# Causal mask of a fused decoder layer's attention: from TensorE's accumulation to VectorE, with a changed order on TensorE

## The chip, the cores and the metric

The kernel runs on one core of a Trainium2 chip. The metric is the device time in microseconds (us), from launch to the last output. TensorE is called PE here, its weight loads PEld, VectorE DVE, ScalarE ACT, GpSimd POOL, and SP is the engine that issues most DMAs.

## What is computed

A decoder layer with post-norm: a linear attention with rotary embedding, a causal cross-attention over the context (16 heads of 64, sequence 1024, batch 4), and a mixture feed-forward. The change touches the second part alone:

```python
scores = einsum('bhqd,bhkd->bhqk', q, k) * SCALE
scores = where(k_index > q_index, -inf, scores)     # causal
weights = exp(scores - max) / sum
out = einsum('bhqk,bhkd->bhqd', weights, v)
```

## The kernel before

The layer runs as four stages, one behind the other: keys and values, projections, attention, feed-forward. The attention stage handles 64 heads (4 batches by 16), one per period. Each engine has its program written out by hand, with semaphores between them.

**Two passes over the scores.** A softmax needs the row maxima first. The maxima pass computes q times k with queries on the partitions (`maxima` on PE, the matmul at L980), and DVE reduces each piece to a column of maxima (`maxima` on DVE, L1073). A head has 12 such pieces (`m_pieces`) of 256 to 512 columns, 4736 columns in all; eight of them hold a diagonal block of 128 columns. There a second matmul (L983) adds the mask in PSUM: the identity times a 128x128 tile of 0 and -1e30. After the twelfth piece `join_maxima` (L1080) reduces the column pairs, PE transposes the result (`transposed_maxima`, L991, called T here) and DVE writes it as a row with `shift_row` (L1088). A DMA puts that row under q, so that the second pass gets the scores with the maximum already taken off.

The scores pass computes the transposed scores, keys on the partitions, as two accumulated matmuls (`scores`, L1001 and L1005), again 12 pieces of 256 to 512 columns (`s_pieces`), three for each of four p. In each p the pieces x = 0 and x = 2 hold a diagonal block, and a third matmul (L1007) adds the mask there. ACT then takes the exponential (L930) of each piece. When the three pieces of a p are done, ACT copies the 1152 columns to float16 (`at_w_hi`, L934), and POOL subtracts to get the rest (`at_w_lo`, L949).

**Values.** PE multiplies both halves with the values: for each of 36 block pairs a matmul of 195 columns with `at_w_hi` (L1028) and one of 130 with `at_w_lo` (L1030), three pairs in each step. They run three p later than the scores (`LAG`). DVE sums the parts of the output (`sum_parts`, L1101, four per head) and divides (`normalise`, L1110 and L1113).

**Order.** A period has four p of three steps x each. In the step (p, x) PE issues: the scores of its own head, the maxima piece of a head one or two ahead, then three value pairs of an older (head, p). At (2, 0) the value pairs and T come between the scores and the maxima. DVE goes through the same steps in its own fixed order; an instruction that waits there holds up all behind it.

**Buffers.** Maxima pieces have two PSUM banks (`ps_m`): a piece's matmul waits until the piece two before it is reduced (`m_read`). Score pieces have two (`ps_s`): a piece's matmul waits until the exponential of the piece two before is done (`w_full_ready`). ACT's copy of a p waits for the p's three exponentials, and ACT takes the next p's pieces only after the copy.

The functions that the change touches, and what calls them:

Of the kernel before, what the change touches and what calls it, by code (L numbers as in the profile page):

```python
# [28 lines left out]
P = 128  # L29
# [725 lines left out]
def stage_attention(nc, sems, ident, q_hi_d, q_lo_d, k_hi_d, k_lo_d, v_parts_d, x1, attn, ahead):  # L755

    with ExitStack() as stage:
# [19 lines left out]
        mask_q = c.sb("at_mask_q", [P, P], BF16)  # L777
        mask_k = c.sb("at_mask_k", [P, P], BF16)
# [16 lines left out]
        m_ready, m_read, m_done = c.sem("at_m_ready"), c.sem("at_m_read"), c.sem("at_m_done")  # L795
        s_ready, w_full_ready = c.sem("at_s_ready"), c.sem("at_w_full_ready")
# [39 lines left out]
        with nc.Block() as block:  # L836
            @block.sync
            def _(sp):
# [42 lines left out]
                def first_rows_ahead():  # L881
# [3 lines left out]
                    sp.dma_start(ahead.x2_rows[:, 0, :].rearrange("p (h d) -> p h d", h=H),  # L885
# [37 lines left out]
            def _(act):  # L923
                def weights(n, p):

                    act.wait_ge(w_lo_ready, n * STEPS + p + 1)
                    for x, (j, _, first, last, at) in enumerate(s_pieces[p]):
# [16 lines left out]
            def _(pool):  # L944
# [15 lines left out]
                pool.affine_select(out=mask_q[:, :], in_=mask_q[:, :], pattern=[[-1, P]], compare_op=ALU.is_ge,  # L960
                                   fill=MASKED, base=0, channel_multiplier=1).then_inc(consts, 1)
# [5 lines left out]
            def _(pe):  # L967
                def maxima(h, slot):
# [7 lines left out]
                    if slot == 2 * EACH + 2 and not (h is first_head or h is second_head):  # L976
                        pe.wait_ge(o_final, n - 1)
                    out, at = ps_m[(u * M_SLOTS + slot) % 2], i * P - first
                    diagonal = 0 <= at < last - first
                    mm = pe.matmul(out[:, 0:last - first], q_split[:, a, i * P:(i + 1) * P],  # L980
                                   k_twice[:, a, first:last], start=True, stop=not diagonal)
                    if diagonal:
                        mm = pe.matmul(out[:, at:at + P], ident16[:, :], mask_q[:, :], start=False, stop=True)  # L983
                    mm.then_inc(m_ready, 1)

                def transposed_maxima(h):
# [5 lines left out]
                                 ).then_inc(m_ready, 1)  # L992

                def scores(h, p, x):
# [20 lines left out]
                def values(h, p, third):  # L1015
# [3 lines left out]
                    for i, j in units[len(units) * third // EACH:len(units) * (third + 1) // EACH]:  # L1019
# [8 lines left out]
                        pe.matmul(o_tile(i, VCOLS), w_hi[:, p, at:at + P], v_parts[:, u, j, :],  # L1028
                                  start=opens, stop=False, skip_group_check=True)
                        mm = pe.matmul(o_tile(i, VLESS), w_lo[:, p, at:at + P], v_parts[:, u, j, 0:VLESS],  # L1030
# [6 lines left out]
                def period(h, before2, before, after, after2, after3):  # L1037
                    for p in range(STEPS):
                        late = (h, p - LAG) if p >= LAG else (before, p - LAG + STEPS) if before else None
                        soon = after if p < 2 else after2  # L1040
                        for x in range(EACH):
                            scores(h, p, x)
                            if p == 2 and x == 0:
                                if late:
                                    values(*late, x)
                                if after:
                                    transposed_maxima(after)
                            if soon:
                                maxima(soon, (p + 2) % STEPS * EACH + x)
                            if late and not (p == 2 and x == 0):  # L1050
# [15 lines left out]
            def _(dve):  # L1066
                def maxima(h, slot):
                    n, a, u, _, _ = h
                    i, x, first, last = m_pieces[slot]
                    if slot == 0 and not (h is first_head or h is second_head):  # L1070
                        dve.wait_ge(m_done, n - 1)
                    dve.wait_ge(m_ready, n * M_SLOTS + slot + 1)
                    dve.tensor_reduce(mx2[:, u, i, x:x + 1],  # L1073
                                      ps_m[(u * M_SLOTS + slot) % 2][:, 0:min(last, (i + 1) * P) - first],
                                      AX_X, ALU.max).then_inc(m_read, 1)
# [6 lines left out]
                def shift_row(h):  # L1082

                    n, a, u, _, turn2 = h
                    dve.wait_ge(m_ready, n * M_SLOTS + M_SLOTS)
# [30 lines left out]
                def period(h, before2, before, after, after2, after3):  # L1116
                    for x in range(EACH):
                        if after:
                            maxima(after, 2 * EACH + x)
# [467 lines left out]
```

## Time and profile before

| | us |
|---|---|
| median of 3 runs | 3343.41 |
| lowest, highest | 3342.08, 3344.5 |
| the profiled execution, its own time | 3339.53 |
| its span from first to last instruction | 3337.8 |
| attention stage in that span, first maxima matmul to the end of the values | about 1613 to 2530 |

Of the span PE is busy 95%, DVE 59%, POOL 41% and ACT 33%. Rows of the trace name a line, the operation, its output and input tiles, and the shape. In rows of the order of time the first number is the start in us from the start of the span, the second the duration in us. Matmuls are pipelined: a row's duration holds the way through the array, so what a matmul costs PE is read from one start to the next.

### The profile page before, as it was taken

What the parts mean: (1) busy time and instruction counts of PE and PEld (TensorE: products, weight loads), DVE (VectorE), ACT (ScalarE), POOL (GpSimd) and SP (SyncE); (2) the same over time, 40 slices, a digit from 0 to 9 for tenths busy, and PEclk for the clock granted to TensorE, in tenths of its full rate; (3) what the DMA queues carried; (4) which work ended last, traced back from release to release, by engine and by line L of the source; (5) the groups of instructions that cost most, each with busy time, mean ns of one, the idle gap of its engine ahead of it and who ended that gap; (6) DMA issues with size and microseconds to landing.
All of it is one profiled execution on the core that took longest, in us unless ns stands there. A gap on an engine that the chain in (4) does not pass through costs nothing. (4 is left out here: it accounts for less than half of the span.)

```text
span 3337.8 us, 56498 instructions
## 1 busy us (share of the span) xinstructions
PE 3165.9 (95%) x19456; PEld 2625.0 (79%) x19456; DVE 1969.9 (59%) x3292; ACT 1103.4 (33%) x1697; POOL 1373.8 (41%) x685
## 2 busy tenths in 40 slices
PE   6999999995999999999699999999997999999997
PEld 4888888874888888888477777777775888888886
DVE  4555555453333333333566666666664888888887
ACT  3322222223212212212377777777772000000000
POOL 2654555441223223222366666666663222222221
PEclk9999999996999999999799999999998999999998
DMA  6655545544333333332666666666677111111110
GB/s 213 217 214 214 213 180 208 202 168 157 121 126 113 107 126 113 107 126 89 150 162 161 161 158 159 157 157 158 158 185 288 57 69 63 69 63 69 63 69 38
DMA packets 261890, 469.52 MB, mean 141 GB/s; under 512 B 84048, under 2 KB 150224, under 8 KB 261584
## 3 DMA queue, kind: packets, MB, share of 16 engines
q1 hardware_dynamic: 185632, 400.17, 39.4%
q10 hardware_dynamic: 71600, 51.91, 4.7%
q0 software_dynamic: 4608, 16.78, 1.3%
q8 instruction: 30, 0.49, 0.1%
q14 instruction: 20, 0.16, 0.0%
HBM read 308.75 MB, written 159.78 MB: 140 GB/s over the span
## 5 line engine op out<-in xcount | busy, mean ns | idle before, releaser
L949 POOL TENSOR_TENSOR at_w_lo<-at_w_full,at_w_hi 128x1152 f16<-128x1152 f32 x256 | 609.9, 2382 | 321.6 <-ACT at_w_hi L934 319.7
L1073 DVE TENSOR_REDUCE at_mx<-at_ps_m 128x1 f32<-128x512 f32 (+3 forms) x768 | 419.9, 554 | 243.0 <-PE at_ps_m L983 138.7
L930 ACT ACTIVATE at_w_full<-at_ps_s 128x512 f32<-128x512 f32 (+3 forms) x768 | 372.1, 485 | 279.7 <-PE at_ps_s L1007 185.4
L1028 PE MATMUL at_ps_o<-at_v_parts,at_w_hi 128*128 128x195 bf16 x2304 | 409.5, 248 | 1.4 <-POOL at_w_lo L949 1.4
L1030 PE MATMUL at_ps_o<-at_v_parts,at_w_lo 128*128 128x130 bf16 x2304 | 387.3, 221 | 0.0
L980 PE MATMUL at_ps_m<-at_k_twice,at_q_split 128*128 128x512 f32 (+2 forms) x768 | 309.5, 405 | 24.8 <-DMA at_k_twice<-k_hi_d 21.6
L1001 PE MATMUL at_ps_s<-at_q_split,at_k_twice 128*128 128x512 f32 (+2 forms) x768 | 321.7, 419 | 0.4 <-ACT at_w_full L930 0.2
L71 PE MATMUL pr_ps_q<-pr_xt_hi,pr_w_hi 128*128 128x256 f32 x1024 | 294.1, 287 | 28.9 <-DVE pr_w_lo L718 28.8
L1420 DVE SCALAR_TENSOR_TENSOR ff_vx<-ff_h_x,ff_w 128x1024 bf16<-128x1024 f32 x256 | 315.2, 1231 | 4.5
L934 ACT ACTIVATE at_w_hi<-at_w_full 128x1152 f16<-128x1152 f32 x256 | 298.0, 1164 | 8.1
L72 PE MATMUL pr_ps_q<-pr_xt_lo,pr_w_hi 128*128 128x256 f32 x1024 | 291.5, 285 | 0.0
L73 PE MATMUL pr_ps_q<-pr_xt_hi,pr_w_lo 128*128 128x256 f32 x1024 | 291.4, 285 | 0.0
L1005 PE MATMUL at_ps_s<-at_q_shift,at_k_rest 128*128 128x512 f32 (+2 forms) x768 | 262.7, 342 | 1.7 <-DMA at_k_rest<-k_lo_d 1.7
L94 POOL TENSOR_TENSOR ff_mv<-ff_mv,ff_minus_half 128x1 f32<-128x1 f32 x64 | 94.2, 1472 | 395.3 <-DVE ff_mv L85 395.3
L1028 PEld LDWEIGHTS at_ps_o<-at_v_parts,at_w_hi 128*128 128x128 f16 x2304 | 225.7, 98 | 23.9 <-issue 8.8
L71 PE MATMUL pr_ps_o<-pr_w_hi,pr_y_hi 128*128 128x512 f32 x512 | 206.6, 404 | 32.3 <-DVE pr_y_lo L694 32.3
L1030 PEld LDWEIGHTS at_ps_o<-at_v_parts,at_w_lo 128*128 128x128 f16 x2304 | 225.2, 98 | 0.0
L71 PE MATMUL kv_ps_k<-kv_w_hi,kv_xt_hi 128*128 128x512 f32 x512 | 201.3, 393 | 23.6 <-DVE kv_w_lo L385 22.6
L71 PEld LDWEIGHTS pr_ps_q<-pr_xt_hi,pr_w_hi 128*128 128x128 f32 x1024 | 198.1, 193 | 31.0 <-issue 16.0
L71 PE MATMUL kv_ps_v<-kv_w_hi,kv_xt_hi 128*128 128x512 f32 x512 | 200.7, 392 | 8.8 <-DVE kv_w_lo L385 8.7
L71 PE MATMUL ff_ps_h<-ff_w_hi,ff_x2t_hi 128*128 128x512 f32 x512 | 204.0, 398 | 3.9 <-DVE ff_x2t_lo L1404 3.9
L73 PE MATMUL pr_ps_o<-pr_w_hi,pr_y_lo 128*128 128x512 f32 x512 | 205.2, 401 | 0.0
(153 smaller groups left out, 7325.1 us busy)
## 6 DMA issues: line engine op xcount, KB each, us to landing
at_k_twice<-k_hi_d SPq DMA_DIRECT2D x128, 256.0 KB, 5.4
v_parts_d<-kv_cv_parts SPq DMA_DIRECT2D x32, 780.0 KB, 6.8
at_v_parts<-v_parts_d SPq DMA_DIRECT2D x64, 390.0 KB, 3.2
kv_xt_raw<-in_x_t SPq DMA_DIRECT2D x32, 512.0 KB, 5.8
kv_w_raw<-in_ctx_t SPq DMA_DIRECT2D x32, 512.0 KB, 6.8
kv_w_raw<-in_ctx_v SPq DMA_DIRECT2D x32, 512.0 KB, 6.8
k_hi_d<-kv_ck_hi SPq DMA_DIRECT2D x32, 512.0 KB, 2.8
k_lo_d<-kv_ck_lo SPq DMA_DIRECT2D x32, 512.0 KB, 3.0
```

What stands on the lines that cost most here:

```text
L71: pe.matmul(out, lhs_hi, rhs_hi, start=first, stop=False)
L72: pe.matmul(out, lhs_hi, rhs_lo, start=False, stop=False)
L73: return pe.matmul(out, lhs_lo, rhs_hi, start=False, stop=last)
L930: act.activation(w_full[:, p, at + start:at + last], ps_s[slot % 2][:, start - first:last - first], ACT.Exp, scale=DH ** -0.5).then_inc(w_ ...
L934: act.activation(w_hi[:, p, :], w_full[:, p, :], ACT.Copy).then_inc(w_hi_ready, 1)
L949: pool.tensor_tensor(w_lo[:, p, :], w_full[:, p, :], w_hi[:, p, :], ALU.subtract).then_inc(w_lo_ready, 1)
L980: mm = pe.matmul(out[:, 0:last - first], q_split[:, a, i * P:(i + 1) * P], k_twice[:, a, first:last], start=True, stop=not diagonal)
L1001: pe.matmul(out, k_twice[:, a, keys], q_split[:, a, first:last], start=True, stop=False)
L1028: pe.matmul(o_tile(i, VCOLS), w_hi[:, p, at:at + P], v_parts[:, u, j, :], start=opens, stop=False, skip_group_check=True)
L1030: mm = pe.matmul(o_tile(i, VLESS), w_lo[:, p, at:at + P], v_parts[:, u, j, 0:VLESS], start=False, stop=j == min(i, TPB // 2), skip_group_c ...
L1073: dve.tensor_reduce(mx2[:, u, i, x:x + 1], ps_m[(u * M_SLOTS + slot) % 2][:, 0:min(last, (i + 1) * P) - first], AX_X, ALU.max).then_inc(m_ ...
L1420: dve.scalar_tensor_tensor(out=product, in0=h, scalar=0.0, in1=w2[:, k, :], op0=ALU.max, op1=ALU.mult, accum_out=logits[:, k:k + 1]).then_ ...
```

## The change

- **Scores pass.** The mask matmul L1007 is gone; the second matmul closes the group and raises `s_ready`. A new DVE step `mask_scores` waits for it and adds the float32 tile `mask_k` to the 128 diagonal columns of the PSUM bank, in place. ACT waits for this (`s_masked`) on the pieces with a diagonal, and for `s_ready` on the others.
- **Maxima pass.** The mask matmul L983 is gone. On the eight pieces with a diagonal DVE runs `tensor_tensor_reduce`: it adds `mask_q`, now 512 float32 columns of which the last 128 hold the triangle, and takes the maximum in one instruction, which also writes the sum as bfloat16 to a scratch tile `masked` of two buffers. Ahead of it stands a semaphore increment (`gate`) that carries its waits.
- **PE order in a step.** Maxima piece, then scores, then T where there is one, then the value pairs. In a pair `at_w_lo` (130 columns) now comes first and `at_w_hi` (195) second.
- **DVE order.** `mask_scores` stands behind the maxima piece in each step with a diagonal; `sum_parts` 1, 2 and 3 now follow `shift_row`: one in (2, 1), two after (2, 2).
- T has a semaphore of its own (`t_ready`).
- To make room, one of three row buffers of the feed-forward stage moves from a tile that is kept to one of that stage.

```diff
-        mask_q = c.sb("at_mask_q", [P, P], BF16)
-        mask_k = c.sb("at_mask_k", [P, P], BF16)
+        mask_q = c.sb("at_mask_q", [P, BANK])
+        masked = c.sb("at_masked", [P, 2, BANK], BF16)
+        gate = c.sem("at_gate")
+        mask_k = c.sb("at_mask_k", [P, P])
+        s_masked = c.sem("at_s_masked")
...
-                        act.wait_ge(s_ready, n * S_SLOTS + slot + 1)
+                        if part == 0:
+                            act.wait_ge(s_masked, n * STEPS * 2 + p * 2 + (1 if x == 0 else 2))
+                        else:
+                            act.wait_ge(s_ready, n * S_SLOTS + slot + 1)
...
                     mm = pe.matmul(out[:, 0:last - first], q_split[:, a, i * P:(i + 1) * P],
-                                   k_twice[:, a, first:last], start=True, stop=not diagonal)
-                    if diagonal:
-                        mm = pe.matmul(out[:, at:at + P], ident16[:, :], mask_q[:, :], start=False, stop=True)
+                                   k_twice[:, a, first:last], start=True, stop=True)
...
-                    mm = pe.matmul(out, k_rest[:, u, keys], q_shift[:, u, first:last], start=False, stop=part > 0)
-                    if part == 0:
-                        mm = pe.matmul(ps_s[slot % 2][:, j * P - first:(j + 1) * P - first], ident16[:, :],
-                                       mask_k[:, :], start=False, stop=True)
-                    mm.then_inc(s_ready, 1)
+                    pe.matmul(out, k_rest[:, u, keys], q_shift[:, u, first:last], start=False, stop=True
+                              ).then_inc(s_ready, 1)
...
                         for x in range(EACH):
-                            scores(h, p, x)
-                            if p == 2 and x == 0:
-                                if late:
-                                    values(*late, x)
-                                if after:
-                                    transposed_maxima(after)
                             if soon:
                                 maxima(soon, (p + 2) % STEPS * EACH + x)
-                            if late and not (p == 2 and x == 0):
+                            scores(h, p, x)
+                            if p == 2 and x == 0 and after:
+                                transposed_maxima(after)
+                            if late:
                                 values(*late, x)
...
+                    if last > i * P:
+                        dve.wait_ge(m_read, n * M_SLOTS + slot + 1)
+                        dve.sem_inc(gate, 1)
+                        dve.tensor_tensor_reduce(masked[:, (u * M_SLOTS + slot) % 2, 0:width], found, mask_q[:, BANK - width:BANK], 1.0, -3.0e38,
+                                                 ALU.add, ALU.max, mx2[:, u, i, x:x + 1]).then_inc(m_read, 1)
+                    else:
+                        dve.tensor_reduce(mx2[:, u, i, x:x + 1], found, AX_X, ALU.max).then_inc(m_read, 1)
+
+                def mask_scores(h, p, x):
...
+                    if part == 0:
+                        dve.wait_ge(s_ready, h[0] * S_SLOTS + slot + 1)
+                        diagonal = ps_s[slot % 2][:, j * P - first:(j + 1) * P - first]
+                        dve.tensor_tensor(diagonal, diagonal, mask_k[:, :], ALU.add).then_inc(s_masked, 1)
...
                     if after:
                         join_maxima(after)
-                    if before:
-                        sum_parts(before, 1)
-                    if after:
                         shift_row(after)
                     for x in range(EACH):
                         if after2:
                             maxima(after2, x)
-                        if x < 2 and before:
-                            sum_parts(before, 2 + x)
+                        mask_scores(h, 2, x)
+                        if x > 0 and before:
+                            sum_parts(before, x)
+                    if before:
+                        sum_parts(before, 3)
```

## Rows read from the trace of the kernel before

**Rows 1.** Stretch, us; busy of PE, PEld, DVE, ACT, POOL (instructions); PE clock, DMA.
```profile
1634.50:2508.50 874.00, 872.19 (x7737) 694.58 (x7738) 595.37 (x1236) 627.97 (x993) 591.26 (x249) 1.00 0.65 161
```

**Rows 2.** Timeline, PE: the transpose T of the second head and of the last.
```profile
1634.52 0.27 PE L991 MATMUL at_ps_m<-ident,at_mx 128*8 128x128 f32 x1 [0.50 <-DVE at_mx L1080]
...
2508.56 0.27 PE L991 MATMUL at_ps_m<-ident,at_mx 128*8 128x128 f32 x1
```

**Rows 3.** Timeline, PE, parts of the steps (2, 0) and (2, 1) of one head.
```profile
2000.12 0.28 PE L1005 MATMUL at_ps_s<-at_q_shift,at_k_rest 128*128 128x256 f32 x1
2000.24 0.23 PE L1007 MATMUL at_ps_s<-at_mask_k,at_ident 128*128 128x128 bf16 x1
...
2000.94 0.50 PE L980 MATMUL at_ps_m<-at_k_twice,at_q_split 128*128 128x512 f32 x1
2001.27 0.40 PE L1001 MATMUL at_ps_s<-at_q_split,at_k_twice 128*128 128x512 f32 x1
2001.51 0.40 PE L1005 MATMUL at_ps_s<-at_q_shift,at_k_rest 128*128 128x512 f32 x1
...
2002.28 0.22 PE L1030 MATMUL at_ps_o<-at_v_parts,at_w_lo 128*128 128x130 bf16 x1
2002.33 0.25 PE L1028 MATMUL at_ps_o<-at_v_parts,at_w_hi 128*128 128x195 bf16 x1
2002.42 0.22 PE L1030 MATMUL at_ps_o<-at_v_parts,at_w_lo 128*128 128x130 bf16 x1
2002.44 0.42 PE L1001 MATMUL at_ps_s<-at_q_split,at_k_twice 128*128 128x384 f32 x1
2002.70 0.34 PE L1005 MATMUL at_ps_s<-at_q_shift,at_k_rest 128*128 128x384 f32 x1
2002.88 0.23 PE L1007 MATMUL at_ps_s<-at_mask_k,at_ident 128*128 128x128 bf16 x1
2002.92 0.36 PE L980 MATMUL at_ps_m<-at_k_twice,at_q_split 128*128 128x256 f32 x1
2003.13 0.23 PE L983 MATMUL at_ps_m<-at_mask_q,at_ident 128*128 128x128 bf16 x1
2003.19 0.25 PE L1028 MATMUL at_ps_o<-at_v_parts,at_w_hi 128*128 128x195 bf16 x1
```

**Rows 4.** Timeline, DVE, attention: four instructions back to back.
```profile
2009.07 0.69 DVE L1113 TENSOR_TENSOR at_o_sum<-at_o_raw,at_ps_m 128x512 f32<-128x512 f32 x1
2009.67 0.42 DVE L1073 TENSOR_REDUCE at_mx<-at_ps_m 128x1 f32<-128x256 f32 x1
2010.01 0.56 DVE L1101 TENSOR_REDUCE at_o_raw<-at_ps_o 128x130 f32<-128x390 f32 x1
2010.48 0.55 DVE L1073 TENSOR_REDUCE at_mx<-at_ps_m 128x1 f32<-128x384 f32 x1
```

**Rows 5.** Groups by line and shape, DVE: shape, count | busy us, mean ns | idle before.
```profile
L1073 DVE TENSOR_REDUCE at_mx<-at_ps_m 128x1 f32<-128x512 f32 x320 | 219.9, 687 | 127.7 <-PE at_ps_m L980 73.9 <-PE at_ps_m L983 52.7 <-issue 0.2
L421 DVE SCALAR_TENSOR_TENSOR kv_acc<-kv_v_rows,kv_rinv,kv_acc 128x1024 f32<-128x1024 f32 x28 | 91.6, 3272 | 22.7 <-POOL kv_rinv L303 22.7
```

**Rows 6.** Timeline, DVE, feed-forward: an instruction with an accumulator; one behind a semaphore increment.
```profile
2749.15 1.22 DVE L1420 SCALAR_TENSOR_TENSOR ff_vx<-ff_h_x,ff_w 128x1024 bf16<-128x1024 f32 x1
2750.30 0.08 DVE L1420 DVE_READ_ACCUMULATOR ff_vx<-ff_h_x,ff_w 128x1 f32 x1
2750.42 1.23 DVE L1420 SCALAR_TENSOR_TENSOR ff_vx<-ff_h_x,ff_w 128x1024 bf16<-128x1024 f32 x1
...
2758.23 0.21 DVE L83 BATCH_NORM_AGGREGATE ff_mv<-ff_stats 128x2 f32<-128x12 f32 x1 [0.16 <-DVEq L82]
```

**Rows 7.** Timeline, ACT, attention: the copy of a p and the exponentials behind it.
```profile
1999.83 1.16 ACT L934 ACTIVATE at_w_hi<-at_w_full 128x1152 f16<-128x1152 f32 x1
2000.90 0.36 ACT L930 ACTIVATE at_w_full<-at_ps_s 128x256 f32<-128x256 f32 x1
2001.94 0.60 ACT L930 ACTIVATE at_w_full<-at_ps_s 128x512 f32<-128x512 f32 x1 [0.68 <-PE at_ps_s L1005]
```

More of the change, by code:

```diff
@@ L926, in weights @@
                     act.wait_ge(w_lo_ready, n * STEPS + p + 1)
-                    for x, (j, _, first, last, at) in enumerate(s_pieces[p]):
+                    for x, (j, part, first, last, at) in enumerate(s_pieces[p]):
                         slot, start = p * EACH + x, max(first, j * P)
-                        act.wait_ge(s_ready, n * S_SLOTS + slot + 1)
+                        if part == 0:
+                            act.wait_ge(s_masked, n * STEPS * 2 + p * 2 + (1 if x == 0 else 2))
+                        else:
+                            act.wait_ge(s_ready, n * S_SLOTS + slot + 1)
                         act.activation(w_full[:, p, at + start:at + last], ps_s[slot % 2][:, start - first:last - first],
@@ L959, in _ @@
                 pool.wait_ge(cleared, 2)
-                pool.affine_select(out=mask_q[:, :], in_=mask_q[:, :], pattern=[[-1, P]], compare_op=ALU.is_ge,
-                                   fill=MASKED, base=0, channel_multiplier=1).then_inc(consts, 1)
+                pool.affine_select(out=mask_q[:, :], in_=mask_q[:, :], pattern=[[-1, BANK]], compare_op=ALU.is_ge,
+                                   fill=MASKED, base=BANK - P, channel_multiplier=1).then_inc(consts, 1)
                 pool.affine_select(out=mask_k[:, :], in_=mask_k[:, :], pattern=[[1, P]], compare_op=ALU.is_ge,
@@ L977, in maxima @@
                         pe.wait_ge(o_final, n - 1)
-                    out, at = ps_m[(u * M_SLOTS + slot) % 2], i * P - first
-                    diagonal = 0 <= at < last - first
+                    out = ps_m[(u * M_SLOTS + slot) % 2]
                     mm = pe.matmul(out[:, 0:last - first], q_split[:, a, i * P:(i + 1) * P],
-                                   k_twice[:, a, first:last], start=True, stop=not diagonal)
-                    if diagonal:
-                        mm = pe.matmul(out[:, at:at + P], ident16[:, :], mask_q[:, :], start=False, stop=True)
+                                   k_twice[:, a, first:last], start=True, stop=True)
                     mm.then_inc(m_ready, 1)
@@ L1027, in values @@
                         at = (0 if j == p else (TPB - p) * P) + (i - j) * P
-                        pe.matmul(o_tile(i, VCOLS), w_hi[:, p, at:at + P], v_parts[:, u, j, :],
+                        pe.matmul(o_tile(i, VLESS), w_lo[:, p, at:at + P], v_parts[:, u, j, 0:VLESS],
                                   start=opens, stop=False, skip_group_check=True)
-                        mm = pe.matmul(o_tile(i, VLESS), w_lo[:, p, at:at + P], v_parts[:, u, j, 0:VLESS],
+                        mm = pe.matmul(o_tile(i, VCOLS), w_hi[:, p, at:at + P], v_parts[:, u, j, :],
                                        start=False, stop=j == min(i, TPB // 2), skip_group_check=True)
@@ L1071, in maxima @@
                         dve.wait_ge(m_done, n - 1)
[L1072 to L1075, printed above, removed]
+                    dve.wait_ge(m_ready, n * len(m_pieces) + slot + 1)
+                    width = min(last, (i + 1) * P) - first
+                    found = ps_m[(u * M_SLOTS + slot) % 2][:, 0:width]
+                    if last > i * P:
[6 more added lines that the diff above has]
+                def mask_scores(h, p, x):
+                    j, part, first, last, _ = s_pieces[p][x]
+                    slot = p * EACH + x
+                    if part == 0:
+                        dve.wait_ge(s_ready, h[0] * S_SLOTS + slot + 1)
+                        diagonal = ps_s[slot % 2][:, j * P - first:(j + 1) * P - first]
+                        dve.tensor_tensor(diagonal, diagonal, mask_k[:, :], ALU.add).then_inc(s_masked, 1)
                 def join_maxima(h):
@@ L1119, in period @@
                             maxima(after, 2 * EACH + x)
+                        mask_scores(h, 0, x)
                         if x == 0 and before2:
@@ L1126, in period @@
                             maxima(after, 3 * EACH + x)
+                        mask_scores(h, 1, x)
                     if after:
                         join_maxima(after)
-                    if before:
-                        sum_parts(before, 1)
-                    if after:
                         shift_row(after)
@@ L1140, in period @@
                             maxima(after2, EACH + x)
+                        mask_scores(h, 3, x)
                 dve.sem_inc(m_read, 2)
```

13 lines of the change are left out of this document (7 added, 6 removed).

## The prediction, made before the changed kernel was built

> **What bounds the kernel now.** I read the page's slices first: in the attention stage PE is full, every other engine has room. The busy times of the steady stretch say it in numbers: PE works 872.2 of 874.0 us at a granted clock of 1.00 (2.4 GHz), DVE 595, ACT 628, POOL 591 [rows 1]. Then the unit: from the T of the second head to that of the last there are 62 periods in 2508.56 - 1634.52 = 874.04 us, so a head costs 14.10 us [rows 2]. Per head DVE is busy 595.4 / 62 = 9.6 us and ACT 10.1. Last, PE's timeline, read start to start, since a matmul's duration holds its way through the array. What PE is spared shortens the stage until another engine is late; the question is how soon DVE is.
>
> **What PE is spared, per head.**
> 1. Eight masks on maxima (L983), each 2003.13 to 2003.19, 0.065 us: 0.52.
> 2. Eight masks on scores (L1007). Each costs more than its columns: from it through a 256-column maxima matmul takes 2002.88 to 2003.13 = 0.25 [rows 3], while a 256-column matmul behind a long one takes 0.12 (2000.12 to 2000.24). So 0.13 for mask and the f32 weight load that so short a matmul can't cover: 1.04.
> 3. Scores now follow the maxima piece, not a value matmul. Behind a value matmul they lose weight-load time: 2002.42 to 2002.70 is 0.28 for 130 and 384 columns, where 0.055 (2002.28 to 2002.33) and 0.18 (2002.70 to 2002.88) would do, 0.045 lost. Behind a long matmul nothing is lost: 512 columns take 0.24 (2001.27 to 2001.51). The maxima piece now has the exposed place, behind a 195-column matmul (0.09 to cover the load, not 0.055): I take half of the loss away, 12 x 0.02 = 0.25, between 0 and 0.5.
> 4. The 512-column piece behind T took 2000.94 to 2001.27 = 0.33; it stands elsewhere now: 0.09.
>
> Sum 1.90 (1.6 to 2.2): PE alone would need 12.2 us a head.
>
> **What DVE gets, per head.** Back to back, DVE starts an instruction about 0.08 before the last one's duration is over: the 0.69 of L1113 costs 0.60, the 0.56 of `sum_parts` 0.47, a 256-column reduction 0.34 [rows 4]. A column costs (0.55 - 0.42) / 128 = 1.02 ns.
> - `mask_scores`, eight: the trace has no DVE add of 128 columns in place in PSUM. L1113, which reads PSUM and SBUF, takes 0.69 for 512 columns beside a busy POOL [rows 4], so 128 take 0.69 - 384 x 1.02 ns = 0.30; start to start 0.22. Bounds 0.2 and 0.4 for the unseen write into PSUM. 8 x 0.22 = 1.76.
> - Masked maxima, eight, in place of reductions with the same columns. Nearest rows: L1420, two f32 streams with an accumulator, costs 1.22 for 1024 columns and then a separate read of 0.08, 1.27 start to start, against 1.14 without the read (1.22 less 0.08) [rows 6]; a plain 512-column reduction takes 0.687 [rows 5]. So +0.10 each, 0.8; below 0 nothing speaks for a gain, since the column rate is the same. The `gate`: behind such an increment an instruction started 0.16 after the one before ended, behind a plain wait 0.04 (2750.30 + 0.08 to 2750.42) [rows 6]. So up to 0.12 each where DVE idles at the wait, nothing where work is queued and the increment is handled meanwhile: 0 to 1.0.
>
> By place, back to back: four plain reductions 2.14 (3 x 0.60, 0.34), eight masked ones 4.27 (0.70 for 512 columns to 0.30 for 128), masks 1.76, `sum_parts` 1.88, `normalise` 0.87, join and shift 0.45: 11.4 us, 12.3 with all gates. That is as long as PE's 12.2, in a fixed order with waits: neither will run full.
>
> **What that queue costs PE.** New wait: ACT's exponential waits for DVE on eight of twelve pieces, and behind it on ACT stands the copy of the p. I walk one period, time 0 at the end of the last maxima piece of (1, 2).
> - PE then does scores (0.24 for 256 columns twice), values 0.43 (three pairs of 0.14), a 512-column piece 0.26, scores 0.24, T: it starts at 1.25 (the piece waits 0.1 for its bank). DVE has masked the piece and the scores and joined by 1.1, waits for T, and has written the row by about 1.8. So DVE begins (2, 0) 0.8 behind its input.
> - From there it is full: 0.60 + 0.22 + 0.70 + 0.47 + 0.43 + 0.22 + 0.47 + 0.47 + 0.60 and the mask of (3, 0), 0.30, ending at 6.25. That is three `sum_parts` and two 512-column pieces in one p, while PE finished those scores at 4.6.
> - Exponential of 384 columns 0.48 (0.36 for 256, 0.60 for 512 [rows 7]), handover 0.03 (2001.51 + 0.40 to 2001.94 [rows 3, 7]): the bank for the scores of (3, 2) comes free at 6.8. PE, which lost 0.2 on the maxima banks, could have had it at 6.2: 0.75 lost in all.
> - In p = 0 `normalise` and a `sum_parts` set DVE back again: the mask of (0, 2) ends at about 11.45. Its exponential 0.28, the copy 1.07 start to start [rows 7], the exponential of (1, 0) 0.48: scores of (1, 2) can start at 13.36, PE was there at 13.1: 0.25 lost.
>
> So 12.2 + 0.1 + 0.75 + 0.25 = 13.3, and 0.1 for four handovers from DVE to ACT that this trace doesn't show: 13.4. The same walk with masked maxima as cheap as the reductions gives 12.95; with all gates and 0.85 for a masked 512-column piece 13.8.
>
> **Costed at nothing.** SP: the shift row must land before the next head's first scores, six steps of 1.1 us later. POOL: 591.3 / 62 = 9.5 of 13.4 us [rows 1]. The larger `mask_q` is filled while the first head's loads run. Feed-forward buffers: the same loads at the same points. The start, 18 pieces, 12 masked, runs on DVE: +1 us.
>
> **The sum.** 62 x (14.10 - 13.4) = 43, less 1: -42. The profiled execution's own 3339.5 becomes 3297.5; it stands 3.9 under the median of 3343.4, so I forecast 3301.
>
> **The rivals.**
> - *DVE keeps up better* (12.95, the accumulator read overlaps, gates vanish): 62 x 1.15 = 71, 3273. For: in (3, x) DVE has little to do. Against: L1420's 0.08 row. Chance 0.19.
> - *PE stays the bound* (12.2): 62 x 1.9 = 118, 3226. Against: DVE's own sum. 0.06.
> - *DVE is the bound, at the upper prices* (in-place PSUM adds at 0.4, every gate exposed): 13.8 to 14.1, 3325 to 3343 and a little above. 0.18.
> - *Slower: the masked maximum streams at two cycles a column.* A head's eight have 2816 columns; at 1.02 ns more each that is 2.9 on DVE, 14.3 to 15.2 in all; at 14.9 a head 62 x 0.8 = 50 more: 3393. It decides from about 0.95 ns more per column, where DVE passes 14.1. For: L421, two f32 streams, took 3272 ns for 1024 columns [rows 5], in a stage where POOL works in SBUF too. Against: L1420, two f32 streams from SBUF, 1.22 us for 1024 [rows 6], and L1113 beside a busy POOL 0.69 for 512 [rows 4]; the new instruction reads one stream from PSUM, as L1113 does. 0.13. The Trainium skill, Vector Engine (DVE) Microarchitecture Reference, Points that are easy to get wrong, says that an instruction of this shape with two non-bf16 SBUF sources runs at half throughput, which would be this rival's 3393; L1420 is such a case here and doesn't show it.
>
> The forecast (3285 to 3320) has 0.44.
>
> **How the numbers follow.** Range 3262 to 3350: the forecast, the better and the upper-price case, 0.81; left out are PE as the bound and the slower case. About 0.2% (7 us) is what a measurement of this kernel can tell from no change. Faster: 0.44 + 0.19 + 0.06 + 0.05 of the upper-price case = 0.74; same: 0.09 of that case; slower: 0.13 + 0.04 = 0.17.
>
> **What would show it.** In the profile after: no L983 and L1007 rows; T to T about 13.4; maxima and scores without lost weight-load time behind each other; DVE over 85% busy in the stretch; PE idle in (3, x) before scores, released by ACT, and ACT idle before that, released by DVE. A masked 512-column maximum near 0.70 and a read of 0.08 behind it; a mask near 0.30. I am wrong if a masked maximum takes 1 us, or if PE is still full. The weakest term is DVE's time between T and (3, 0): each 0.1 on its ten instructions moves a head by up to 1 us.

## The result and the profile after

The median of five runs is 3328.49 us (3324.72 to 3331.36) against 3343.24 (3340.1 to 3344.5) for the kernel before on the same chip: a ratio of 0.9952, interval 0.9935 to 0.9968. The change is worth 14.8 us, where 42 were forecast; 3328.49 lies inside the range and 27 us from the forecast of 3301.

The same stretch as in [rows 1], from the T of the second head to that of the last, busy time of PE, PEld, DVE, ACT and POOL (instructions), then PE's granted clock and DMA:

```profile
1634.50:2494.00 859.50, 829.85 (x6744) 630.55 (x6744) 678.28 (x2232) 615.19 (x996) 592.20 (x249) 1.00 0.66 164
```

PE no longer fills its stretch (829.85 of 859.50, 872.19 of 874.00 before), DVE has risen from 595 to 678, and the clock is at 1.00, 2.4 GHz, in both. The T's of [rows 2] again, of the second head and of the last:

```profile
1637.24 0.27 PE L995 MATMUL at_ps_m<-ident,at_mx 128*8 128x128 f32 x1
...
2494.54 0.27 PE L995 MATMUL at_ps_m<-ident,at_mx 128*8 128x128 f32 x1
```

From the one to the other it is 857.30 / 62 = 13.83 us a head, against 14.10 before and 13.4 forecast. That is 16.7 us less over 62 periods. The rest of the span takes 6.0 us of it away (3327.1 against 3337.8 is 10.7): the second T stands 2.7 us later, and 3.3 more come behind the last one. The first maxima matmul already starts at 1615.82 (1612.98 before), ahead of any work that was changed, and over the kernels below this start lies anywhere from 1610.0 to 1622.0; so I don't charge these 6 us to the change and compare kernels from T to T.

What DVE got, by line and shape (count | busy us, mean ns | idle before):

```profile
L1087 DVE TENSOR_TENSOR at_ps_s<-at_ps_s,at_mask_k 128x128 f32<-128x128 f32 x512 | 149.3, 292 | 47.9 <-PE at_ps_s L1009 47.9
L1076 DVE CUSTOM_DVE_ANT_0 at_masked<-at_ps_m,at_mask_q 128x384 bf16<-128x384 f32 x192 | 106.5, 555 | 27.5 <-PE at_ps_m L986 27.5
L1076 DVE CUSTOM_DVE_ANT_0 at_masked<-at_ps_m,at_mask_q 128x512 bf16<-128x512 f32 x128 | 88.6, 692 | 41.0 <-PE at_ps_m L986 38.7 <-DVE at_mx L1079 0.2
L1076 DVE DVE_READ_ACCUMULATOR2_ANT at_mx<- 128x1 f32 x512 | 42.7, 83 | 0.0
```

A masked maximum of 512 columns takes 692 ns, as a plain reduction did (687 [rows 5]); the read behind it 83 ns; an in-place mask of 128 PSUM columns 292 ns. DVE's prices are the forecast ones (0.70, 0.08, 0.30), and a column costs (692 - 555) / 128 = 1.07 ns, close to the forecast's 1.02.

Where PE waits now is read from its timeline, here for the stretch from one head's (3, 2) to the next head's (2, 1), with the idle time in front of a row in brackets:

```profile
2001.56 0.38 PE L986 MATMUL at_ps_m<-at_k_twice,at_q_split 128*128 128x256 f32 x1
2002.29 0.50 PE L1005 MATMUL at_ps_s<-at_q_split,at_k_twice 128*128 128x512 f32 x1 [0.34 <-ACT at_w_full L937]
2002.62 0.40 PE L1009 MATMUL at_ps_s<-at_q_shift,at_k_rest 128*128 128x512 f32 x1
...
2003.22 0.24 PE L1031 MATMUL at_ps_o<-at_v_parts,at_w_hi 128*128 128x195 bf16 x1
2003.24 0.48 PE L986 MATMUL at_ps_m<-at_k_twice,at_q_split 128*128 128x512 f32 x1
2003.56 0.39 PE L1005 MATMUL at_ps_s<-at_q_split,at_k_twice 128*128 128x512 f32 x1
2003.79 0.40 PE L1009 MATMUL at_ps_s<-at_q_shift,at_k_rest 128*128 128x512 f32 x1
...
2005.44 0.25 PE L1031 MATMUL at_ps_o<-at_v_parts,at_w_hi 128*128 128x195 bf16 x1
2005.63 0.42 PE L986 MATMUL at_ps_m<-at_k_twice,at_q_split 128*128 128x384 f32 x1
2005.89 0.28 PE L1005 MATMUL at_ps_s<-at_q_split,at_k_twice 128*128 128x256 f32 x1
2006.01 0.28 PE L1009 MATMUL at_ps_s<-at_q_shift,at_k_rest 128*128 128x256 f32 x1
...
2006.51 0.36 PE L986 MATMUL at_ps_m<-at_k_twice,at_q_split 128*128 128x256 f32 x1
2006.71 0.34 PE L1005 MATMUL at_ps_s<-at_q_split,at_k_twice 128*128 128x384 f32 x1
...
2008.62 0.42 PE L986 MATMUL at_ps_m<-at_k_twice,at_q_split 128*128 128x384 f32 x1
2008.99 0.38 PE L1005 MATMUL at_ps_s<-at_q_split,at_k_twice 128*128 128x256 f32 x1
2009.21 0.28 PE L1009 MATMUL at_ps_s<-at_q_shift,at_k_rest 128*128 128x256 f32 x1
...
2009.69 0.25 PE L1031 MATMUL at_ps_o<-at_v_parts,at_w_hi 128*128 128x195 bf16 x1
2009.93 0.50 PE L986 MATMUL at_ps_m<-at_k_twice,at_q_split 128*128 128x512 f32 x1
...
2010.50 0.27 PE L995 MATMUL at_ps_m<-ident,at_mx 128*8 128x128 f32 x1
...
2010.95 0.25 PE L1031 MATMUL at_ps_o<-at_v_parts,at_w_hi 128*128 128x195 bf16 x1
2011.37 0.50 PE L986 MATMUL at_ps_m<-at_k_twice,at_q_split 128*128 128x512 f32 x1 [0.17 <-DVE at_minus_max L1100]
```

The idle time in brackets is only part of a stall, since the duration in the row before covers the rest; start to start shows all. A maxima piece behind a value pair starts 0.02 to 0.03 later where nothing holds it (2003.22 to 2003.24). It takes 0.19 at (0, 2) (2005.44 to 2005.63), 0.24 at (2, 0) and 0.42 at (2, 1). Scores start 0.20 behind a 256-column piece (2006.51 to 2006.71) but 0.73 at (3, 2), and the second matmul 0.33 behind the first in place of 0.23. At (1, 2) it is 0.37 and 0.22 in place of 0.26 and 0.12. Summed over seven heads from 1900 us on, as the time beyond the unstalled step of the same kind:

| place | waits for | us a head |
|---|---|---|
| scores of (3, 2) | ACT's exponential of (3, 0), behind DVE's mask | 0.63 |
| scores of (1, 2) | ACT's exponential of (1, 0) | 0.24 |
| maxima piece at (2, 0) | the masked maximum of the piece one step before, (1, 2), which has the same bank, as T takes a turn in the two | 0.22 |
| maxima piece at (2, 1) | `shift_row`, which reads T's bank | 0.26 |
| maxima piece at (0, 2) | `normalise`, which borrows a maxima bank | 0.23 |
| others | | 0.06 |
| sum | | 1.64 |

13.82 - 1.64 = 12.18 is PE's own work. The chain of waits in that head, on DVE's timeline:

```profile
2001.42 0.29 DVE L1087 TENSOR_TENSOR at_ps_s<-at_ps_s,at_mask_k 128x128 f32<-128x128 f32 x1
...
2009.31 0.56 DVE L1076 CUSTOM_DVE_ANT_0 at_masked<-at_ps_m,at_mask_q 128x384 bf16<-128x384 f32 x1 [0.41 <-PE at_ps_m L986]
...
2011.03 0.28 DVE L1100 TENSOR_SCALAR at_minus_max<-at_ps_m 8x128 fp32r<-8x128 f32 x1 [0.88 <-PE at_ps_m L995]
```

The masked maximum starts 0.27 after its matmul's end (2008.62 + 0.42 to 2009.31), and the read of its accumulator behind it ends at 2009.88; the piece of (2, 0) follows at 2009.93. `shift_row` starts 0.26 after T's end (2010.50 + 0.27 to 2011.03) and ends at 2011.31; the piece of (2, 1) follows at 2011.37. The mask of (3, 0) ends at 2001.71, 6.45 us after the end of the last maxima piece of (1, 2) in that period (1994.84 + 0.42), where the walk of the prediction put it at 6.25.

### The profile page after: what moved, and what is told of

It is laid out like the page before. It is cut to its first block and busy times, and to the rows that moved or that the text cites. A ratio compares the mean times of both kernels' runs of the same rounds, so it can differ in the third digit from the quotient of the medians.

```text
span 3327.1 us, 56532 instructions
## 1 busy us (share of the span) xinstructions
PE 3122.6 (94%) x18432; PEld 2559.2 (77%) x18432; DVE 2060.8 (62%) x4316; ACT 1088.5 (33%) x1697; POOL 1372.4 (41%) x685
## 5 line engine op out<-in xcount | busy, mean ns | idle before, releaser
L937 ACT ACTIVATE at_w_full<-at_ps_s 128x512 f32<-128x512 f32 (+3 forms) x768 | 347.0, 485 | 281.5 <-DVE at_ps_s L1087 277.6
L1029 PE MATMUL at_ps_o<-at_v_parts,at_w_lo 128*128 128x130 bf16 x2304 | 395.2, 224 | 1.7 <-POOL at_w_lo L956 1.7
L986 PE MATMUL at_ps_m<-at_k_twice,at_q_split 128*128 128x512 f32 (+2 forms) x768 | 332.5, 435 | 31.2 <-DMA at_k_twice<-k_hi_d 21.9
L1076 DVE CUSTOM_DVE_ANT_0 at_masked<-at_ps_m,at_mask_q 128x384 bf16<-128x384 f32 (+3 forms) x512 | 267.0, 522 | 72.9 <-PE at_ps_m L986 67.7
L1029 PEld LDWEIGHTS at_ps_o<-at_v_parts,at_w_lo 128*128 128x128 f16 x2304 | 208.2, 97 | 128.9 <-issue 117.4
L1005 PE MATMUL at_ps_s<-at_q_split,at_k_twice 128*128 128x512 f32 (+2 forms) x768 | 279.0, 363 | 24.0 <-ACT at_w_full L937 24.0
L72 PE MATMUL pr_ps_o<-pr_w_lo,pr_y_hi 128*128 128x512 f32 x512 | 205.6, 402 | 0.0
```

The source lines that it names most:

```text
L72: pe.matmul(out, lhs_hi, rhs_lo, start=False, stop=False)
L1005: pe.matmul(out, k_twice[:, a, keys], q_split[:, a, first:last], start=True, stop=False)
L1076: dve.tensor_tensor_reduce(masked[:, (u * M_SLOTS + slot) % 2, 0:width], found, mask_q[:, BANK - width:BANK], 1.0, -3.0e38, ALU.add, ALU.m ...
```

## The experiments

Each edit is made on the changed kernel unless it says otherwise. Medians and ratios are against the kernel before on the same chip; a head is from T to T, the mean over the same 62 heads; of h1 and h2 it is the median, with the heads that stop given apart.

| kernel | a head, us | median, us | ratio and interval |
|---|---|---|---|
| the change | 13.83 | 3328.5 | 0.9952 [0.9935, 0.9968] |
| f1_no_masks | 12.83 | 3263.4 | 0.9761 [0.9745, 0.9777] |
| f2_order_only | 14.02 | 3340.4 | 0.9988 [0.9976, 1.0] |
| f3_dve_maxima_only | 13.41 | 3305.4 | 0.9889 [0.9872, 0.9905] |
| f4_dve_scores_only | 13.87 | 3328.7 | 0.9957 [0.994, 0.9973] |
| g1_one_wait | 13.66 | 3320.3 | 0.993 [0.9903, 0.9958] |
| g2_shift_moved | 13.72 | 3322.9 | 0.9938 [0.9918, 0.9959] |
| g3_both_waits | 13.55 | 3317.0 | 0.9919 [0.9892, 0.9946] |
| g4_maxima_both_waits | 13.26 | 3294.2 | 0.9843 [0.982, 0.9867] |
| h1_x2_on_pe | 13.75, each fourth 20.2 | 3405.9 | 1.0204 [1.0183, 1.0225] |
| h2_x0_on_pe | 13.68, each fourth 20.8 | 3411.4 | 1.0211 [1.019, 1.0232] |
| h3_maxima_turned | 13.05 | 3279.2 | 0.9818 [0.9802, 0.9835] |
| i1_both_sums | 13.40 | 3304.3 | 0.9886 [0.9869, 0.9902] |
| i2_x2_on_pe_sums | 13.40 | 3296.7 | 0.9863 [0.9847, 0.988] |

**The parts, one by one.** The theory: DVE's fixed order is late, and ACT behind it holds PE's score banks. The rival: the new order on PE asks for maxima banks too early, whoever adds the mask.

f1_no_masks: neither engine adds the mask, and ACT waits for PE alone; the rest stands. DVE's part of the edit:

```diff
-                    if last > i * P:
+                    if False:
...
-                    if part == 0:
+                    if False:
```

> The changed kernel with no causal mask at all (left out on both passes: DVE reduces the unmasked pieces, ACT waits for PE alone). It shows what PE needs in the new order. Theory (PE could do a head in 12.2 us, and the changed kernel's 13.8 is stalls on DVE): T to T 12.1 to 12.4 us, 3220 to 3240 us. Rival (the new order itself costs PE more than was read from the old trace, and DVE is not to blame): T to T over 13 us, over 3280 us.

It took 12.83, between the two. Its PE timeline tells why, at (2, 0) and then at (2, 1):

```profile
2008.36 0.25 PE L1029 MATMUL at_ps_o<-at_v_parts,at_w_hi 128*128 128x195 bf16 x1
2008.57 0.50 PE L984 MATMUL at_ps_m<-at_k_twice,at_q_split 128*128 128x512 f32 x1
...
2009.59 0.25 PE L1029 MATMUL at_ps_o<-at_v_parts,at_w_hi 128*128 128x195 bf16 x1
2009.88 0.50 PE L984 MATMUL at_ps_m<-at_k_twice,at_q_split 128*128 128x512 f32 x1
```

0.21 and 0.29, where 0.03 would do: without any mask, and with DVE's work light, the pieces at (2, 0), (2, 1) and (0, 2) still cost 0.62 a head together. 12.83 - 0.62 = 12.21: PE's own work again. So most of the loss on the maxima banks needs no mask. Whether the order makes it, or PE's shorter work, f1 alone doesn't tell.

f2_order_only: the new order, both masks back on PE.

```diff
-                                   k_twice[:, a, first:last], start=True, stop=True)
+                                   k_twice[:, a, first:last], start=True, stop=not diagonal)
+                    if diagonal:
+                        mm = pe.matmul(out[:, at:at + P], ident16[:, :], mask_q[:, BANK - P:BANK], start=False, stop=True)
...
+                    if part == 0:
+                        mm = pe.matmul(ps_s[slot % 2][:, j * P - first:(j + 1) * P - first], ident16[:, :],
+                                       mask_k[:, :], start=False, stop=True)
```

> The new order on PE and DVE, but both masks stay on PE as matmuls. Theory (a mask behind the second score matmul costs 0.065 us since a value matmul follows it, one behind a maxima piece 0.12 since scores follow it: 8 x 0.185 = 1.5 on top of 12.2): T to T 13.7, 3315 to 3325 us, so the order alone gives as much as the whole change. Rival (the gain of the changed kernel is that of the masks taken off PE): T to T 14.0 to 14.1, 3340 us.

The rival came: 14.02 a head and 3340.4 us, within 0.2% of the kernel before. The order alone brings next to nothing: its maxima pieces wait 0.35 a head for their banks, 0.24 of it at (2, 1), against 0.21 before the change, and PE's own work falls from 14.10 - 0.21 = 13.89 to 14.02 - 0.35 = 13.67.

f3_dve_maxima_only (the masks of the scores on PE, as in f2) and f4_dve_scores_only (those of the maxima on PE, as in f2):

> DVE masks the maxima pieces as in the changed kernel, the scores are masked on PE. Theory (the chain scores, DVE mask, exponential is what gives PE's gain back; without it and with 1.8 us less work on DVE, PE is near its own 12.2 + 8 x 0.065 = 12.7): T to T 12.7 to 13.1, 3256 to 3282 us. Rival (the masked maxima with their gates and the accumulator reads are what holds PE up): T to T 13.6 to 13.9, 3312 to 3330 us.

> DVE masks the scores as in the changed kernel, the maxima pieces are masked on PE. PE alone would need 12.2 + 8 x 0.12 = 13.2. Theory (the chain through the score masks is what holds PE): T to T 13.4 to 13.8, 3300 to 3325 us, hardly better than the changed kernel although DVE has 8 reads and 8 gates less. Rival (the masked maxima are at fault): 13.2, 3288 us.

f3 is faster than the whole change, 13.41, between its two bounds, and its stalls are the maxima pieces alone, 0.76 (0.39 at (2, 0), 0.24 at (2, 1), 0.13 at (0, 2)). ACT no longer holds PE. f4 takes 13.87, just above its bounds and as much as the whole change. So what the masks of the scores on DVE are worth depends on the other half: with the masks of the maxima on PE they gain 0.15 a head (14.02 to 13.87), with those on DVE too they lose 0.42 (13.41 to 13.83), since PE, with less work of its own, then arrives before ACT has freed the bank.

**The waits in front of DVE's instructions.** Masked maxima and `shift_row` have two waits each. Where DVE idles at them, masked maxima start 0.27 to 0.29 after the end of the matmul they wait for, two of the eight in a head; a plain reduction starts 0.04 after it (2003.24 + 0.48 to 2003.76). `shift_row` differs from head to head: of 51 heads between 1700 and 2400 us it starts 0.26 to 0.28 after the end of T in 13, 0.13 to 0.15 in 26, and 0.03 to 0.04 in 12.

g1_one_wait: `gate` carries one wait.

```diff
                     if last > i * P:
-                        dve.wait_ge(m_read, n * M_SLOTS + slot + 1)
                         dve.sem_inc(gate, 1)
```

g2_shift_moved: `shift_row`'s wait for the shift row of an older head goes in front of an earlier `sum_parts`.

```diff
                     dve.wait_ge(t_ready, n + 1)
-                    if not (h is first_head or h is second_head):
-                        dve.wait_ge(shift_loaded[u], turn2 * 16)
...
                         if x == 1 and before:
+                            if after:
+                                dve.wait_ge(shift_loaded[after[2]], after[4] * 16)
                             sum_parts(before, 0)
```

g3_both_waits has both edits, g4_maxima_both_waits both on f3.

> The changed kernel; the gate ahead of a masked maximum carries one wait (for the matmul) in place of two. Theory (a second wait delays the start by about 0.2 us after the release where DVE idles at it): the start of the masked maxima of (1, 1) and (1, 2) behind the end of their matmul falls from 0.27 us to about 0.1, T to T from 13.83 to 13.6 or 13.7, 3315 to 3322 us. Rival (the increment itself costs the delay, the number of waits does not matter): still 0.27, 13.8, 3328 us.

> The changed kernel; the second wait of shift_row (for an old DMA) stands in front of sum_parts 0, where DVE has work queued. Theory (the second wait keeps the shift row back by 0.22 us, and all of DVE's queue after T with it): shift_row starts 0.04 us behind the end of T in place of 0.26, the piece of (2, 1) no longer waits for it, T to T 13.4 to 13.6, 3300 to 3315 us. Rival (DVE's amount of work sets the period, its latencies are taken up elsewhere): 13.8, 3328 us.

> Both of these edits. Theory: they add, T to T 13.2 to 13.5, 3290 to 3307 us, which is the forecast's own period (13.4). Rival (DVE is simply full): 13.7 to 13.8, 3322 to 3328 us.

> DVE masks the maxima alone, the score masks stay on PE, with both edits on the waits. Without the edits this took 13.41. Theory: PE's own work is 12.24 + 8 x 0.065 = 12.76, the bank waits of 0.65 shrink to 0.2 to 0.4, T to T 12.95 to 13.2, 3278 to 3293 us, the best version so far. Rival (the waits on the maxima banks come from DVE's amount of work): 13.4, 3305 us.

From DVE's timeline of g3, at (2, 0):

```profile
2001.71 0.56 DVE L1075 CUSTOM_DVE_ANT_0 at_masked<-at_ps_m,at_mask_q 128x384 bf16<-128x384 f32 x1 [0.41 <-PE at_ps_m L986]
...
2003.22 0.28 DVE L1097 TENSOR_SCALAR at_minus_max<-at_ps_m 8x128 fp32r<-8x128 f32 x1 [0.66 <-PE at_ps_m L995]
```

and from PE's:

```profile
2001.10 0.42 PE L986 MATMUL at_ps_m<-at_k_twice,at_q_split 128*128 128x384 f32 x1
...
2002.91 0.27 PE L995 MATMUL at_ps_m<-ident,at_mx 128*8 128x128 f32 x1
```

The masked maximum now starts 0.19 behind its matmul, where g1's theory had 0.1: the increment costs something too. `shift_row` starts 0.04 behind T, now in every head. g1 gains 0.17 a head, g2 0.11, both together 0.28: they add. g1 fell into its bounds; g2, g3 and g4 gained less than theirs and ended above them by 0.12, 0.05 and 0.06 a head. Latency is part of the loss, not most of it: g3 still stalls 1.36 a head, of which 0.59 at (3, 2).

**Which masks hold ACT.** The theory was that the mask of x = 2, late in each p, makes ACT's copy late, and that the x = 0 masks are harmless.

h1_x2_on_pe and its mirror h2_x0_on_pe: one half of the score masks on PE. ACT's part of the edit in h1 (DVE masks on the same condition, PE adds the masks of x = 2):

```diff
-                        if part == 0:
-                            act.wait_ge(s_masked, n * STEPS * 2 + p * 2 + (1 if x == 0 else 2))
+                        if x == 0:
+                            act.wait_ge(s_masked, n * STEPS + p + 1)
```

> The changed kernel, but the score masks of the pieces x = 2 are matmuls on PE again; DVE masks those of x = 0. Theory (the loop that holds PE runs through the last piece of a p: scores, its mask, exponential, copy, the next p's first exponential, the bank for its x = 2 scores; the mask of x = 0 is hidden behind the copy): ACT's hold on PE, 1.1 us a head, is all but gone, PE gets 4 x 0.065 = 0.26 more, T to T 12.9 to 13.3, 3272 to 3296 us. Rival (all of DVE's masks together fill it up, each as bad as the other): half of the loss goes, 13.5 to 13.7, 3308 to 3320 us.

> The mirror image: the score masks of x = 0 on PE, those of x = 2 on DVE. As many instructions on either engine as in the run before. Theory (the mask of x = 2 is in the loop and stays there): ACT still holds PE for 0.8 to 1.1 us a head, T to T 13.6 to 14.0, 3314 to 3338 us. Rival (amount of DVE work): 13.5 to 13.7 as in the run before.

Three of four heads take 13.75 and 13.68. With the masks of x = 2 on PE (h1) the wait for ACT at (1, 2) is gone, but 0.49 of the 0.63 at (3, 2) stay; with those of x = 0 on PE (h2) 0.17 stay at (1, 2) and 0.47 at (3, 2). So the theory holds at (1, 2) and fell at (3, 2), where most is lost. Each fourth head takes over 20 us, so both lose to the kernel before; that is a stop of another kind (last section). The runs say nothing clean of the masks beyond the undisturbed heads.

**Where the order asks too early.** h3_maxima_turned: g4, and at (2, 0) the scores come ahead of the maxima piece again, as before the change.

```diff
+                            turned = p == 2 and x == 0
-                            if soon:
+                            if soon and not turned:
                                 maxima(soon, (p + 2) % STEPS * EACH + x)
                             scores(h, p, x)
+                            if soon and turned:
+                                maxima(soon, (p + 2) % STEPS * EACH + x)
```

> DVE masks the maxima alone with both edits on the waits (13.26 before), and at (2, 0) PE issues the scores ahead of the maxima piece, as the kernel before did. Theory (that piece waits about 0.28 us for the reduction of the piece issued one step earlier; with the scores in between it finds its bank free): T to T 12.95 to 13.1, 3275 to 3286 us, the best version. Rival (the wait moves on to T or to the piece of (2, 1)): 13.2 to 13.3, 3291 to 3296 us.

13.05 a head and 3279.2 us, within its bounds and the fastest of the kernels that add the mask. In g4 the piece at (2, 0) lost 0.30 a head; here it starts 0.04 behind the mask matmul ahead of it:

```profile
1997.60 0.23 PE L1008 MATMUL at_ps_s<-at_mask_k,at_ident 128*128 128x128 bf16 x1
1997.64 0.48 PE L983 MATMUL at_ps_m<-at_k_twice,at_q_split 128*128 128x512 f32 x1
```

13.26 - 13.05 = 0.21 of the 0.30 reach the mean. In the loop over the heads it is more, 13.27 to 13.00; the mean holds one head of 17.19 behind the loop, in which PE waits 2.5 us for the DMA of the shift row. What is left is 0.16 at (2, 1) and 0.13 at (0, 2).

**Two chains, or DVE's queue alone.** i1_both_sums: g3, and two of the three `sum_parts` that stand ahead of the mask of (3, 0) go behind it.

```diff
-                        if x > 0 and before:
-                            sum_parts(before, x)
-                    if before:
-                        sum_parts(before, 3)
+                        if x == 1 and before:
+                            sum_parts(before, 1)
...
                         mask_scores(h, 3, x)
+                        if x == 0 and before:
+                            sum_parts(before, 2)
+                            sum_parts(before, 3)
```

> The changed kernel with both edits on the waits (13.55), and sum_parts 2 and 3 moved behind the mask of (3, 0), which takes 0.95 us out of DVE's queue between T and that mask. Theory of two chains of one length (DVE's queue up to the mask of (3, 0), and the loop scores of (2, 2), mask, exponential, copy, end at the same time in front of the exponential of (3, 0)): shortening one alone gives little, T to T 13.45 to 13.55, 3312 to 3318 us. Rival (DVE's queue alone is the chain, as the prediction's walk has it): the mask comes 0.95 us earlier and most of the 0.56 lost there goes, 13.0 to 13.2, 3285 to 3295 us.

13.40, between the theories. The waits view, from 1640 to 2480 us (total us, times, longest), first of g3:

```profile
PEld at_ps_s L1005 <- ACT at_w_full L937: 44.1, 124, 0.6
PE at_ps_s L1005 <- ACT at_w_full L937: 20.4, 63, 0.4
```

then of i1:

```profile
PEld at_ps_o L1029 <- DVE at_o_raw L1110: 17.1, 62, 0.3
PEld at_ps_s L1005 <- ACT at_w_full L937: 12.7, 64, 0.6
PE at_ps_s L1005 <- ACT at_w_full L937: 1.0, 3, 0.4
```

The wait for ACT in front of the scores falls from 44.1 to 12.7 us on PEld and from 20.4 to 1.0 on PE, so DVE's place for these sums did cause the loss at (3, 2): it goes from 0.59 to 0.18 a head. But the values of (3, 1) now wait for the moved sums to free their bank, 0.25 a head. Moving DVE's work out of one chain put it into the next.

i2_x2_on_pe_sums: i1 with the masks of x = 2 on PE, as in h1.

> The same, and the score masks of x = 2 on PE: both chains shortened. Read in the heads without the stop that comes once in four heads in the two earlier kernels of this kind. Theory of two chains: 13.0 to 13.25 in those heads (12.5 of PE's own work and 0.5 to 0.7 of other waits), while either edit alone left 13.5 and more. Rival (neither chain matters, only the amount of DVE work): 13.5.

13.40 as well, nearer to the rival than to the theory: the waits for ACT at (3, 2) and (1, 2) are gone, but PE's own work is about 0.25 longer by its four mask matmuls and the maxima banks cost more, 0.31 at (2, 0) and 0.27 at (0, 2). It has no stop at the fourth head, though it splits the masks as h1 does.

## Why the prediction was right in part

The direction held, and so did the prices of DVE's instructions and ACT's hold on PE; the size didn't, 0.27 a head in place of 0.7. What failed is the term for the maxima banks, point 4.

1. *PE's own work, 12.2.* The figure came out, 12.18 after the change and 12.21 in f1, but partly by luck. The working took all of the 14.10 for PE's own work, and 0.21 of it were waits for maxima banks (point 4). So PE was spared 13.89 - 12.18 = 1.71, not 1.90. By f2 the order spares 0.22 (13.89 to 13.67) where items 3 and 4 have 0.34; that leaves 1.49 for the masks, where items 1 and 2 have 1.56.
2. *DVE's prices.* They held: 692 ns, 83 ns and 292 ns, each where the rows named put it. The slower rival, 0.95 ns and more on top for each column, is refuted by the 692 ns for 512 columns. The Trainium skill, Vector Engine (DVE) Microarchitecture Reference, Points that are easy to get wrong, says that an S2S2D2_STT instruction runs at half throughput when it has two non-bf16 sources in SBUF. Here one of the two lies in PSUM, so these rows don't try the rule.
3. *ACT's hold on PE.* It held in place, and nearly in size: 0.63 at (3, 2) and 0.24 at (1, 2) make 0.87; forecast were 0.55 (0.75 less the 0.2 on banks) and 0.25. f3, which takes the score masks off DVE, removes both.
4. *The maxima banks.* This is the step that failed. The walk gave them 0.1 at (2, 0) and, inside the 0.75, 0.2 more behind T, 0.3 in all, and nothing at (0, 2). They cost 0.22 at (2, 0), 0.26 at (2, 1) and 0.23 at (0, 2): 0.71.

At (0, 2) the kernel before lost about as much, 0.19 on the mean over its heads. One of them, where 0.04 would do (2002.88 to 2002.92 [rows 3]):

```profile
1967.29 0.23 PE L1007 MATMUL at_ps_s<-at_mask_k,at_ident 128*128 128x128 bf16 x1
1967.52 0.41 PE L980 MATMUL at_ps_m<-at_k_twice,at_q_split 128*128 128x384 f32 x1
```

At (2, 0) and (2, 1) it lost next to nothing, but had little to spare. DVE's rows that free the two banks, and PE's row of the piece of (2, 1):

```profile
1999.72 0.56 DVE L1073 TENSOR_REDUCE at_mx<-at_ps_m 128x1 f32<-128x384 f32 x1 [0.40 <-PE at_ps_m L983]
...
2001.14 0.28 DVE L1088 TENSOR_SCALAR at_minus_max<-at_ps_m 8x128 fp32r<-8x128 f32 x1
```

```profile
2001.74 0.40 PE L980 MATMUL at_ps_m<-at_k_twice,at_q_split 128*128 128x512 f32 x1
```

The bank of (2, 0) came free at 2000.28 and was taken at 2000.94 [rows 3], that of (2, 1) at 2001.42 and 2001.74: 0.66 and 0.32 later, 0.59 and 0.24 on the mean of 50 heads. Item 3 took the new order as a pure gain of 0.25. But the piece of (2, 0) now stands ahead of the scores, the value pairs and T of its step, and the piece of (2, 1) would come 0.47 behind T's start in place of 1.00. h3 puts the scores of (2, 0) back ahead of the piece, and its loss is gone. How far PE's own pace counts beside the order is seen from f2 and f1: with the masks on PE the same order loses 0.35, without any mask 0.62, after the change 0.71.

5. *The waits.* `gate` was put at up to 0.12 a place and counted only in the upper-price case; where DVE idles at it, it costs 0.23 over a plain wait (0.27 against 0.04). The second wait of `shift_row` was costed at nothing and takes 0.1 in half of the heads and 0.22 in a quarter (0.14 and 0.26 against 0.04). Both lie in the chain that frees the banks of point 4; g3, with one wait fewer at each of the two places, gains 0.28 a head, and its bank waits are 0.55 in place of 0.71.
6. *The ends.* The start was put at +1 us. The second T is 2.7 late, but 2.84 of delay are there before the stage's first matmul; from that matmul to the second T it takes 21.42 us, where it took 21.54. So the +1 didn't come.

The sum: 12.18 + 0.87 + 0.71 + 0.06 = 13.82, against 12.2 + 0.8 + 0.3 + 0.1 = 13.4. Of the 0.42 between them 0.41 is point 4: 0.23 at (0, 2), 0.12 at (2, 0) and 0.06 at (2, 1). The time lies in the stated range only because the range takes in the rival with DVE at its upper prices, 13.8 to 14.1 a head and 3325 to 3343 us. That rival has the right time mostly by luck: two of a head's eight gates are exposed and not all, and the in-place add takes 0.29, not 0.4. DVE is not full either: 678.28 of 859.50 is 79%, where over 85% was named as a sign. It is late at places, and idle for PE at others (0.88 before `shift_row`).

What stays open: at (0, 2), where `normalise` borrows a bank, the loss runs from 0.04 (f2) to 0.27 (i2), and at (2, 1) from 0.16 (g3) to 0.27 (the loop of the changed kernel). No run moved those two pieces, so that the order makes their loss is not shown.

## What to carry to other kernels

Before an instruction is moved ahead on a full engine, look at what its buffer waits for in the old trace: a wait that shows nothing there may be free by a few tenths of a microsecond only (0.59 and 0.24 here), and what the move saves can come back as a stall. Of a change in parts, price each part alone: here masked maxima on DVE with the score masks left on PE, one step turned back, one wait left out and one moved, gives 3279.2 us against 3328.5 for the whole change. And when an engine's fixed order is late for one consumer, moving its work behind that consumer is worth only what the next one can spare: 0.41 a head came free in i1, and 0.25 went at once to the values.

## What was not expected of the hardware

**Waits ahead of a DVE instruction that idles there.** From the end of the matmul as the trace models it: 0.03 to 0.05 us with one wait, 0.18 to 0.21 with an increment and one wait (g1, g3), 0.27 to 0.29 with an increment and two. With two waits and no increment (`shift_row`) it is 0.04, 0.14 or 0.27, by head; what sets it is not known. With one wait (g2, g3) it is 0.04 in every head.

**A stop once per turn of the loop.** In h1 and h2 each fourth head, one turn of the loop over the heads, takes over 20 us. One such place in h1, DVE's timeline:

```profile
2020.29 0.69 DVE L1084 TENSOR_REDUCE at_mx<-at_ps_m 128x1 f32<-128x512 f32 x1 [2.75 <-PE at_ps_m L988]
2022.81 0.21 DVE L1127 RECIPROCAL at_ps_m<-at_o_raw 128x8 f32<-128x8 f32 x1 [1.62 <-issue]
```

PE's timeline of the same place:

```profile
2018.19 0.47 PE L988 MATMUL at_ps_m<-at_k_twice,at_q_split 128*128 128x512 f32 x1
...
2024.01 0.66 PE L988 MATMUL at_ps_m<-at_k_twice,at_q_split 128*128 128x384 f32 x1 [3.38 <-DVE at_o_sum L1130]
```

and the busy time by stretch around it:

```profile
2021.00:2024.00 3.00, 0.00 (x0) 0.03 (x1) 1.23 (x4) 1.08 (x2) 1.26 (x1) 0.85 0.98 219
2024.00:2027.00 3.00, 2.99 (x15) 2.57 (x16) 1.69 (x7) 1.44 (x2) 0.19 (x1) 0.50 0.98 240
2027.00:2030.00 3.00, 3.00 (x16) 2.32 (x15) 0.98 (x3) 1.09 (x2) 2.19 (x1) 0.51 0.80 161
```

DVE starts late twice: its reduction of 2020.29 had its matmul's result at 2018.66, and the reciprocal waits for nothing that the profile shows. PE stands for 3.4 us until DVE has divided, and then works at a granted clock of 0.50 to 0.51, 1.2 GHz, for 6 us; from 2018 to 2021 and from 2030 us on it is 1.00. So a stop of DVE costs PE twice. The DMA queue that the page calls `q14 instruction` moves 20 packets in the kernel before, 42 after the change, and 87 in h1 and in h2.

In three stretches of 56 us (from 1756, 1812 and 2000 us), about a turn of the loop each, h1 has 5 of these packets, and two lie in 2018 to 2022, at the stop; the changed kernel has none in those stretches, nor has i2, which splits the masks as h1 does. That DVE's instructions were loaded anew in each turn fits all of this, but why h1 and h2 need it and i2 doesn't was not tried, and stays open.
